# Second attention: sixteen heads in two sets of 64 stack rows, with maximum and score products taking turns

### What does this kernel compute?

```python
x = x + attn_a(layernorm(x))      # 8 heads of 16, causal
x = x + ffn(layernorm(x))         # 8 experts, each token to its best 2
x = x + attn_b(layernorm(x))      # 16 heads of 8, the part that changes
x = x + ffn(layernorm(x))

def attn_b(x, Wq, Wk, Wv):        # x: 16 batches x 256 tokens x 128, float32
    q = (x @ Wq.T).reshape(N, S, 16, 8).transpose(0, 2, 1, 3)     # k, v likewise
    energy = jnp.einsum('nhqd,nhkd->nhqk', q, k)
    attn = jax.nn.softmax(energy / jnp.sqrt(8.0), axis=3)
    out = jnp.einsum('nhql,nhld->nhqd', attn, v)
    return out.transpose(0, 2, 1, 3).reshape(N, S, D)
```

### What does the change do?

The second attention's heads are laid in two sets of eight. Set 0 has its stacks in rows 0 to 49, set 1 in rows 64 to 113. Each stack has six pairs of parts instead of nine (48 rows, and two for the maxima), as the first attention has. Groups of four heads come from the two sets in turn. A stack takes six transfers a set, twelve instead of four a batch, and the maxima four instead of two. In `banks` the two maximum products and the two score products are issued in turns, after the waits of both banks; they always lie in different sets. The order of the heads in the weights follows.

```diff
-    dict(H=16, hd=8, causal=False, products=9, ones=64, groups=4, with_key=[(0, 3, 3)]),
+    dict(H=16, hd=8, causal=False, products=6, ones=32, groups=4, with_key=[(0, 1, 3), (1, 1, 2), (2, 1, 1)]),
...
+    _l["sets"] = 1 if _l["causal"] else 2
+    _l["in_set"] = _l["H"] // _l["sets"]
...
+def row_of(layer, h):
+    return P // 2 * (h // layer["in_set"]), h % layer["in_set"]
...
-    heads = [4 * g + j for j in range(4)]
+    heads = [g % layer["sets"] * layer["in_set"] + 4 * (g // layer["sets"]) + j for j in range(4)]
...
+                    if L["sets"] == 2:
+                        for i in range(2):
+                            at = P // 2 + L["rows"] + i
+                            nc.sync.dma_start(qst[at:at + 1, sl[EXPS], 0:n, :], mparts[2 * n:2 * H, sl[EXPS], i, :])\
+                                .then_inc(s_(f"m2_in{sl[EXPS]}"), 16)
...
+                    for of_set in range(L["sets"]):
+                        at, landed = P // 2 * of_set, s_(f"st2_in{i3}" if of_set else f"st_in{i3}")
+                        for j, of, n in L["with_key"]:
+                            rows = n * hd
+                            dst = kst[at:at + of * rows, i3, 0:L["in_set"], :].rearrange("p h t -> p (h t)")
+                            nc.sync.dma_start(dst, key_rows(i3, L, j, of, n, of_set)).then_inc(landed, 16)
+                            for _ in range(of):
+                                dst = qst[at:at + rows, i3, 0:L["in_set"], :].rearrange("p h t -> p (h t)")
+                                nc.sync.dma_start(dst, query_rows(i3, L, n, of_set)).then_inc(landed, 16)
+                                at += rows
...
+                def exp_head(st, g, k, i):
+                    c, heads = score_banks(L, g)[k]
+                    kc, q0, w = {"wide": (0, 0, T), "narrow": (1, P, P)}.get(c, (c, 0, T))
+                    r0, h = row_of(L, heads[i])
+                    return nc.tensor.matmul(pS[(g * NB + k) % 2][:, i * w:(i + 1) * w],
+                                            kst[r0:r0 + R + 2, sl[st], h, kc * P:(kc + 1) * P],
+                                            qst[r0:r0 + R + 2, sl[st], h, q0:q0 + w],
+                                            start=not L["causal"], stop=True, skip_group_check=True)
...
                 def banks(g, k):
-                    max_bank(g, k)
-                    if g == 0:
-                        exp_bank(LAST, G - 1, k)
-                    else:
-                        exp_bank(EXPS, g - 1, k)
+                    st, of = (LAST, G - 1) if g == 0 else (EXPS, g - 1)
+                    if L["sets"] == 1 or MAXIMA not in on_ or st not in on_:
+                        max_bank(g, k)
+                        exp_bank(st, of, k)
+                        return
+                    max_ready(g, k)
+                    exp_ready(st, of, k)
+                    max_head(g, k, 0)
+                    exp_head(st, of, k, 0)
+                    max_head(g, k, 1).then_inc(s_("max_ps"), 1)
+                    exp_head(st, of, k, 1).then_inc(s_("exp_ps"), 1)
```

More of the change, by code:

```diff
@@ L89 @@
     _l["banks"] = 3 if _l["causal"] else 4
+    _l["sets"] = 1 if _l["causal"] else 2
+    _l["in_set"] = _l["H"] // _l["sets"]
     _l["stacks"] = sum(1 + of for _, of, _ in _l["with_key"])
+    assert _l["sets"] == 1 or _l["rows"] + 2 <= P // 2
     assert sum(of * n for _, of, n in _l["with_key"]) == _l["products"]
@@ L327, in build @@
             s_(f"l_in{i}")
-        for name in "y_in scr_w st_in m_in t_cp scat w_in xt_in y_out".split():
+        for name in "y_in scr_w st_in st2_in m_in m2_in t_cp scat w_in xt_in y_out".split():
             for i in range(RING):
@@ L641, in stacked, with key_rows, query_rows @@
             return nth(b, slot, 0) * n[li] + len(range(slot, B, RING)) * li * n[0]
[L643 to L650, removed]
+        def key_rows(slot, L, j, of, n, i):
+            w = L["in_set"] * T
+            src = scr[slot][1][j:j + of].rearrange("s (r h) t -> (s r) (h t)", h=L["H"])[:, i * w:(i + 1) * w]
+            return src.unsqueeze(1).to_broadcast([of * L["hd"], n, w]) if n > 1 else src
+        def query_rows(slot, L, n, i):
+            w = L["in_set"] * T
+            return scr[slot][0][0:n].rearrange("s (r h) t -> r s (h t)", h=L["H"])[:, :, i * w:(i + 1) * w]
         def sp_attention(sp, li, tiles_done, tiles=None):
@@ L665, in step @@
                         sp.wait_ge(made, V[EXPS], apart=True)
-                        nc.sync.dma_start(qst[L["rows"] + i:L["rows"] + i + 1, sl[EXPS], 0:H, :],
-                                     mparts[0:2 * H, sl[EXPS], i, :]).then_inc(s_(f"m_in{sl[EXPS]}"), 16)
+                        n = L["in_set"]
+                        nc.sync.dma_start(qst[L["rows"] + i:L["rows"] + i + 1, sl[EXPS], 0:n, :],
+                                          mparts[0:2 * n, sl[EXPS], i, :]).then_inc(s_(f"m_in{sl[EXPS]}"), 16)
+                    if L["sets"] == 2:
[3 more added lines that the diff above has]
+                                .then_inc(s_(f"m2_in{sl[EXPS]}"), 16)
                 if STACK in on_:
@@ L697, in step @@
                         sp.wait_ge(f"st_in{i2}", stacked(b[2] - RING, i2, li), apart=True)
+                        if L["sets"] == 2:
+                            sp.wait_ge(f"st2_in{i2}", nth(b[2] - RING, i2, 0) * 16 * L["stacks"], apart=True)
                     nc.sync.dma_start(scr[i2].rearrange("a s p t -> p (a s) t"),
@@ L752, in count, with exp_ready @@
                     return min(n, B * (li + 1)) if isinstance(n, int) else n
[L754 to L758, removed]
+                def exp_ready(st, g, k):
                     pe.wait_ge("exp_done", e0 + (b[st] * G + g) * NB + k - 1)
@@ L761, in exp_bank, with max_ready @@
                         pe.wait_ge(f"m_in{sl[st]}", nth(b[st], sl[st], li) * 32)
-                    dst = pS[(g * NB + k) % 2]
+                    if k == 0 and g == 1 and L["sets"] == 2:
+                        pe.wait_ge(f"m2_in{sl[st]}", nth(b[st], sl[st], 0) * 32)
+                    c, dst = score_banks(L, g)[k][0], pS[(g * NB + k) % 2]
                     if c == "wide":
                         mask(dst[:, :].rearrange("p (a w) -> p a w", a=2)[:, :, 0:P], maske_n[:, 0:2, :])
-                        kc, q0, w = 0, 0, T
                     elif c == "narrow":
                         mask(dst[:, :], maske_n[:, :, :].rearrange("p a q -> p (a q)"))
-                        kc, q0, w = 1, P, P
-                    else:
[L770 to L781, removed]
-                    c, heads = score_banks(L, g)[k]
+                def exp_head(st, g, k, i):
+                    c, heads = score_banks(L, g)[k]
+                    kc, q0, w = {"wide": (0, 0, T), "narrow": (1, P, P)}.get(c, (c, 0, T))
[4 more added lines that the diff above has]
+                                            start=not L["causal"], stop=True, skip_group_check=True)
+                def max_ready(g, k):
                     pe.wait_ge("max_read", e0 + (b[4] * G + g) * NB + k - 1)
@@ L785, in max_bank @@
                         pe.wait_ge(f"st_in{sl[4]}", stacked(b[4], sl[4], li))
-                    dst = pM[(g * NB + k) % 2]
+                    if k == 0 and g == 1 and L["sets"] == 2:
+                        pe.wait_ge(f"st2_in{sl[4]}", nth(b[4], sl[4], 0) * 16 * L["stacks"])
+                    c, dst = score_banks(L, g)[k][0], pM[(g * NB + k) % 2]
                     if c == "wide":
                         mask(dst[:, :].rearrange("p (a w) -> p a w", a=2)[:, :, P:T], maskm_n[:, 0:2, :])
-                        qc, w = 1, T
@@ L790, in max_bank @@
                     elif c == "narrow":
                         mask(dst[:, :], maskm_n[:, :, :].rearrange("p a q -> p (a q)"))
[L792 to L798, removed]
@@ L799, in max_bank, with max_head @@
-                    mm.then_inc(s_("max_ps"), 1)
-                def banks(g, k):
-                    max_bank(g, k)
-                    if g == 0:
-                        exp_bank(LAST, G - 1, k)
-                    else:
-                        exp_bank(EXPS, g - 1, k)
+                def max_head(g, k, i):
+                    c, heads = score_banks(L, g)[k]
+                    qc, w = {"wide": (1, T), "narrow": (0, P)}.get(c, (c, T))
+                    r0, h = row_of(L, heads[i])
+                    return nc.tensor.matmul(pM[(g * NB + k) % 2][:, i * w:(i + 1) * w],
+                                            qst[r0:r0 + R, sl[4], h, qc * P:(qc + 1) * P],
+                                            kst[r0:r0 + R, sl[4], h, 0:w],
+                                            start=not L["causal"], stop=True, skip_group_check=True)
@@ new lines, in exp_bank, with max_bank @@
+                def exp_bank(st, g, k):
+                    if st in on_:
+                        exp_ready(st, g, k)
+                        for i in range(len(score_banks(L, g)[k][1])):
+                            mm = exp_head(st, g, k, i)
```

(19 more changed lines are left out.)

### Where does the old version spend its time?

The page is one execution under the profiler, slowest core; times in us unless marked ns, Lnnn a source line. Parts: engine busy times, 40 slices in busy tenths (PEclk is TensorE's granted clock), DMA queues, the critical chain, the costliest instruction groups (busy, mean ns, idle before and its releaser), DMA issues.

```text
span 917.9 us, 20564 instructions
## 1 busy us (share of the span) xinstructions
PE 770.7 (84%) x6160; PEld 546.2 (60%) x6160; DVE 607.7 (66%) x2229; ACT 468.9 (51%) x1116; POOL 448.8 (49%) x583
## 2 busy tenths in 40 slices
PE   3699999998878999976999999999998789999920
PEld 1456656665767888862555555555554568988910
DVE  3456667665546566655778888887886464666657
ACT  3356666665232333331677777777767322333324
POOL 3003454545455457555525656765323555655643
PEclk9999999998898999985799999999999898999965
DMA  7635555551555778744444344444321557788764
GB/s 211 144 88 126 132 122 121 135 124 49 176 177 166 231 224 257 222 146 123 111 136 125 105 134 134 127 121 127 113 75 34 169 178 216 234 246 246 220 165 127
DMA packets 109421, 140.37 MB, mean 153 GB/s; under 512 B 14688, under 2 KB 88544, under 8 KB 106752
## 3 DMA queue, kind: packets, MB, share of 16 engines
q1 hardware_dynamic: 100688, 121.26, 48.9%
q0 software_dynamic: 8640, 17.97, 5.9%
HBM read 101.96 MB, written 35.75 MB: 150 GB/s over the span
## 4 chain that ended last, share of the span: by engine, by line
PE 56%; DVE 15%; issue 8%; ACT 6%; DMA 6%; POOL 3%; SPq 2%; another core or an unknown queue 2%; POOLq 0%; DVEq 0%; ACTq 0%
PE attn L1688 13%; PE attn L830 7%; PE max L796 6%; PE score L1679 6%; PE max L1679 5%; DVE mx L1115 5%; PE score L772 5%; PE misc L866 3%; PE misc L838 3%; ACT prob L503 2%; PE misc L896 2%; DMA qst<-scr 2%; ACT parts L520 2%; PE max L729 1%
## 5 line engine op out<-in xcount | busy, mean ns | idle before, releaser
L1115 DVE TENSOR_REDUCE mx<-max 128x2 f32<-128x512 f32 x352 | 236.6, 682 | 84.3 <-PE max L796 73.3
L503 ACT ACTIVATE prob<-score 128x512 f32<-128x512 f32 x352 | 206.5, 603 | 109.7 <-PE score L772 100.1
L1438 POOL DMA_INDIRECT xs<-row,index x128 | 129.1, 1009 | 144.1 <-ACT prob L503 120.8
L1768 POOL DMA_INDIRECT ys<-yt,idw x142 | 137.8, 971 | 117.8 <-DVE yt L1742 88.6
L1688 PE MATMUL attn<-wsl,prob 128*128 128x128 f32 x1136 | 153.9, 284 | 19.4 <-ACT prob L1705 7.1
L1688 PEld LDWEIGHTS attn<-wsl,prob 128*128 128x128 f32 x1136 | 140.2, 197 | 28.9 <-DVE prob L1756 11.1
L796 PE MATMUL max<-kst,qst 72*128 72x256 bf16 (+2 forms) x768 | 142.2, 275 | 18.1 <-DVE mx L1115 15.5
L772 PE MATMUL score<-qst,kst 74*128 74x256 bf16 (+2 forms) x768 | 136.0, 265 | 2.3 <-DMA qst<-mparts 1.7
L1705 ACT ACTIVATE prob<-score,wsl 128x256 f32<-128x256 f32 (+1 forms) x78 | 35.5, 455 | 176.0 <-PE score L1679 149.2
L830 PE MATMUL attn<-prob,vaug 128*32 128x256 f32 (+1 forms) x1536 | 116.9, 376 | 1.3 <-ACT prob L503 0.7
L796 PEld LDWEIGHTS max<-kst,qst 72*128 72x128 bf16 (+1 forms) x768 | 61.5, 101 | 81.8 <-DVE mx L1115 41.8
(11 more groups left out here) (163 smaller groups left out, 1180.9 us busy)
## 6 DMA issues: line engine op xcount, KB each, us to landing
wsl<-in_wall SPq DMA_DIRECT2D x78, 578.0 KB
scr<-parts SPq DMA_DIRECT2D x32, 384.0 KB, 3.0
qst<-scr SPq DMA_DIRECT2D x64, 192.0 KB
kst<-scr SPq DMA_DIRECT2D x16, 576.0 KB
xt<-xs SPq DMA_DIRECT2D x64, 132.0 KB
row<-row SPq DMA_DIRECT2D x32, 128.0 KB
yg<-ys SPq DMA_DIRECT2D x32, 128.0 KB, 2.8
kst<-scr SPq DMA_DIRECT2D x16, 192.0 KB
```

Source lines behind the costliest of these rows:

```text
L503: nc.scalar.activation(prob[:, g % 2, k, :], pS[(g * NB + k) % 2][:, :], ACT.Exp)\
L1115: nc.vector.tensor_reduce(mx[:, sl[4], a:a + 2 * n - 1:2], pM[(g * NB + k) % 2][:, :].rearrange("p (h w) -> p h w", h=n), axis=AX.X, op=AL ...
L1438: nc.gpsimd.indirect_dma_start(out=xs, out_offset=bass.IndirectOffsetOnAxis(ap=index[:, slot, c, k:k + 1], axis=0), in_=row[:, slot, c, k, ...
L1768: nc.gpsimd.indirect_dma_start(out=ys, out_offset=bass.IndirectOffsetOnAxis(ap=idw[:, k, c, 0:1].bitcast(U32), axis=0), in_=yt[:, k, c, :] ...
```

### What were the times without the change?

| | before |
|---|---|
| median of 3 runs | 931.99 us (925.79 to 935.62) |
| profiled execution | 919.74 us |
| its span | 917.9 us |
| PE busy | 770.7 us (84%) |
| PEld busy (weight loads) | 546.2 us (60%) |
| DVE busy | 607.7 us (66%) |
| ACT busy | 468.9 us (51%) |
| POOL busy | 448.8 us (49%) |
| maxima reductions, DVE, x352 | 236.6 us, 682 ns each |
| exponentials, ACT, x352 | 206.5 us, 603 ns each |
| maximum products, PE, x768 | 142.2 us, 275 ns each |
| score products, PE, x768 | 136.0 us, 265 ns each |
| moved by DMA | 140.37 MB |

### What was expected?

The prediction took TensorE and VectorE handing time to each other in the second attention as the bound; 1.0 us less in each of 14 steps gave 932 - 14 = 918 us, 8 times in 10 between 903 and 932.

### Faster or slower?

New time over old: 1.0221, so slower.

| | before | after |
|---|---|---|
| median of 10 runs | 926.04 us (917.55 to 935.62) | 949.17 us (935.38 to 955.06) |
| ratio, 95% interval | | 1.0221 (1.0151 to 1.0291) |
| span of the profiled execution | 917.9 us | 948.3 us |
| granted clock, mean of the span | 0.934 | 0.902 |
| PE busy / PEld busy | 770.7 / 546.2 us | 777.1 / 502.1 us |

The kernel became 2.2% slower.

The account below looks back on a forecast made before the run.

Parts of the forecast that it names:

- a full clock taken as given: Second attention, 660 to 676 us and 600 to 640 us: rows read at a full clock, TensorE busy 36.80 us of the latter.
- The products side by side: Second attention's banks: maximum and score products in different row halves run together, four products near 0.22 us instead of 0.44 us.
- 1.0 us less a step: Second attention's chain: seven 0.22 us score pieces, 1.5 us a step, two thirds counted; 14 us over 14 steps.
- The way to a slower kernel that was named: Maximum product also waits for score bank, SyncE's queue delays stacks: 0.7 us a step, 942 us; over 1% slower: 0.10.
- Ten more transfers a step priced at nothing: SyncE's queue: eight stack and two maxima transfers, 6.7 us more a step, fit its idle time and cost nothing.

### Why was the prediction wrong?

The prediction said 918 us, by 1.0 us less in each of 14 steps; the kernel takes 949.17 us against 926.04 us.

**Main cause.** With its products in two sets of 64 rows TensorE is granted the lower clock in parts of the second attention that ran at 1.00 before. From 480 to 700 us the mean clock was 0.92 instead of 1.00, and with the start and the end of the second attention, from 400 to 780 us, TensorE had 122 us at the lower level instead of 53 us; two steps in which the clock fell lost 0.32 and 0.37 us for each. With every product taking the whole array again and the other parts of the change kept (nine products of parts in place of six), the clock was back at 1.00 from 480 to 700 us and the kernel took 936.23 us against 924.37 us, a ratio of 1.0077 where the change has 1.0221. The opposite test points the same way: the kernel before with its products in half the array and none beside another had a mean clock of 0.58 from 480 to 700 us and took 1086.53 us against 931.55 us. The 1.4% between 1.0221 and 1.0077 also hold the waits of weight loads told below; no run parts the two.

**The step that failed first: a full clock taken as given.** The prediction read the clock of 1.00 from the kernel before and kept it for a kernel that does the same products with half the rows in half the time. The row that it read held TensorE busy 36.80 of 40 us, by records that say nothing of how much of the array is at work. The Trainium skill, page "TensorE: Matmul & The Clock Gate", section "Part 1: The HAM clock gate", puts it as "the default state is throttled, and activity releases the throttle". By that rule and the runs here the clock should have been one of the rivals. The traces agree in part: doubling the products in the halves brought 1.00 back. But the time for which TensorE is busy is not all that counts here: with the products in half the array without a partner it was busy 120.00 of 120.00 us, at 0.50.

**The products side by side: right.** Four products of a bank take about 0.23 us instead of 0.44 us. The Trainium skill, page "TensorE: Matmul & The Clock Gate", section "Part 3: Packing small matmuls", says that products in different row groups run at once; here the pair's starts lie within 0.01 us.

**What a bank gains is given back: not foreseen.** Loads of weights for the whole array that follow products in half arrays wait 0.21 us, and did not before; one passage with three changes between the two took 2.56 us where it had taken 2.30 us. With the products of every bank doubled, which gives TensorE its old time a bank at a full clock, steps took 19.1 us; with the same waits and order in the whole array they took 17.7 us.

**1.0 us less a step: measured as nothing at full clock.** The step stays at 17.7 us. The prediction had taken seven pieces of score products, 0.22 us each, in the chain of waits of the kernel before from 660 to 676 us for those of each of 14 steps of 16.5 us. But by then the first stage, which combines the experts' results, has run out (its last transfer is at 607.99 us), and steps there take 16.2 us where those from 490 to 640 us take 17.6 to 17.9 us; from the first maxima transfer at 440.80 us on, the steps in which all stages run are about ten. And a piece of the chain that is shortened does not shorten the chain by as much: in a stretch of the changed kernel at full clock TensorE was busy 3.2 us less in 40 us, and VectorE and ScalarE did the same work in the same time. What sets the 17.7 us was not isolated; it is not the time of these products.

**The way to a slower kernel that was named: at most the smaller part.** It was that a maximum product now also waits for the score buffer, and that SyncE's longer queue delays the stacks. The waits joined for a maximum and a score product, put into the kernel before together with the alternating order, gave 1.0018 (0.9976 to 1.0061).

**Ten more transfers a step priced at nothing: perhaps 0.8% too low.** The kernel that keeps them and the new order of the heads, with every product in the whole array, is 0.8% slower than the kernel before. SyncE still waited for other engines there, 48 of the 220 us from 480 to 700 us, but the kernel before left it 116 us. Whether the transfers or the order of the heads cost the 0.8% stays open.

### What carries over to other kernels?

Before packing products into parts of the array, ask what the packed stretch leaves for TensorE to do: where its products are only a share of the step, as here, the saved time turned into idle time, and the clock followed. A step with a second engine nearly as busy as TensorE (34.19 against 36.80 us in 40) gave nothing for faster products. And count how often the work changes between whole and part arrays: a change cost 0.21 or 0.33 us here, where packing gained 0.21 us in a whole bank of two maximum and two score products.

An experiment that adds work anywhere (here fills on GpSimd, long before the stretch under study) must be read by its stretches and not by its total.

### What did the runs show of the hardware?

- The granted clock follows the part of the array that is taken, not only the time that TensorE is busy: with products over 50 rows one after another, TensorE was busy all the time by its records (120.00 of 120.00 us) at a clock of 0.50; with the same six pairs of parts and 24 rows of zeros, 74 rows in all, the clock was 1.00 from 480 to 700 us. (That kernel also had the joined waits, the alternating products and more transfers, which left the clock at 1.00 in other runs too. It had no changes between whole and half arrays; but with those changes kept and every product in the halves made twice, both halves at once, the clock was 1.00 as well.)
- A load of weights for products over the whole array waits 0.21 us behind products in half of it, and 0.33 us passed where one for a half followed whole-array loads. Between products that all take the whole array there is no such wait: in the kernel before the loads for `misc` began at 545.65 us, while the maximum products begun at 545.53 us (0.39 us) were under way. The Trainium skill, page "TensorE: Matmul & The Clock Gate", section "Part 3: Packing small matmuls", states in its list of what overlaps that loads do so with running products only where the row group differs. Its text ahead of the list also allows a load into a background weight buffer; the trace of the kernel before shows an overlap in the whole array, which the list excludes, and the measurement decides.
- 24 rows of zeros in a bf16 product cost nothing in its time: products of 256 columns began 0.11 us apart with 74 rows as with 50.
